# Reordering TensorE's groups of products within an attention block: values behind scores, output product behind projections

### What does this kernel compute?

```python
x = x + xattn0(ctx, layernorm(x), ctx, Wq, Wk, Wv, Wo)         # causal mask, one softmax over 128 keys
x = x + ffn0(layernorm(x), w_gate, w_up, w_down)               # blockwise fp4 quantise + dequantise around 3 linears, 352 wide
x = x + xattn1(layernorm(x), ctx, Wq, Wk, Wv, Wk_ip, Wv_ip, Wo, bo)  # keys 0:77 and 77:128: own weights, own softmax, summed
x = x + moe(layernorm(x), rw1, rb1, rw2, rb2, w1, b1, w2, b2)  # 8 experts, top 2

# each attention:
q = x @ Wq; k = ctx @ Wk; v = ctx @ Wv                         # 16 heads x 64
attn = softmax(q @ k.T * scale)
out = (attn @ v).reshape(B, N, 1024) @ Wo
```

### What does the change do?

TensorE: the values' product and the even step's transposition move directly behind the scores, ahead of the projections q and k. The output product moves from the end of the odd step to the end of the even step, behind the projections. The odd step ends with its transposition. ScalarE: an even step starts with the copies of the heads and of the transposed probabilities, ahead of the copies of q and k; an odd step takes the copy of the probabilities ahead of V's copy and the exponentials. The scaling of rows in the feed-forward slots (`scale_rows`) is done by VectorE for groups 0 to 3, by ScalarE for the others. VectorE: `update_x` moves from the start of the next even step to the odd step, ahead of the inversion of the sums in layer 0 and behind it in layer 1.

```diff
@@ -322,11 +322,11 @@
         WK = [[l0w(1)], [l1w("Wk"), l1w("Wk_ip")]]
         WV = [[l0w(2)], [l1w("Wv"), l1w("Wv_ip")]]
 
-        HEADS_FROM = STEPS
         FFN_FROM, FFN_TO = 2 * STEPS, (NG - 1) * STEPS - 4
 
         D_AT = [(81, 83, 84, 85), (91, 93, 94, 95), (101, 103, 104, 105), (106, 107, 108, 109), (111, 112, 113, 114),
                 (116, 117, 118, 119), (124, 125, 126, 127), (NG * STEPS + 4,)]
+        ACT_ROWS = GROUPS // 2
         BIAS_AT = 98
         ROUTE_FROM = (114, 117, 120, NG * STEPS)
         LIST_AT = ROUTE_FROM[EARLY_U - 1] + 4
@@ -781,6 +781,52 @@
                     if t == 2:
                         ranks(u, False)
 
+            def turn_probs(n, s, first):
+                if (s >= 2 or not first) and s - 2 < STEPS:
+                    pe.wait_ge(SS["probs_ready"], n - 1)
+                    wait_pos(pe, SS["pT_copied"], n - 2)
+                    if d_at(n - 1)["s"] == 7:
+                        pe.wait_ge(SS["loD"], d_at(n - 1)["d"] + 1)
+                    if n - 1 == BIAS_AT:
+                        pe.wait_ge(MS["bias_copied"], 1)
+                    for j in range(HB):
+                        ins = nc.tensor.transpose(ps_pT[:, j * S:(j + 1) * S], probs[s % 2][:, j, :], ident[:, :])
+                    ins.then_inc(SS["pT_ready"], 1)
+
+            def values(n, s, G, first):
+                if s % 2 == 0 and (s >= 4 or not first) and s < STEPS + 4:
+                    mr = G * BLOCKS + (s - 4) // 2
+                    hr = ((s - 4) // 2) % BLOCKS
+                    pe.wait_ge(SS["pT_copied"], n - 2)
+                    pe.wait_ge(SS["v_copied"], mr + 1)
+                    wait_pos(pe, SS["x_updated"], mr)
+                    for bb in range(PAIR):
+                        for t in range(TILES):
+                            for par in range(2):
+                                i = t * 2 + par
+                                ins = nc.tensor.matmul(
+                                    ps_heads[par * HD:(par + 1) * HD, (bb * TILES + t) * S:(bb * TILES + t + 1) * S],
+                                    V[hr % 2][:, bb, i * HD:(i + 1) * HD],
+                                    probsT[(s - 4 + par) % 4][:, t * PAIR + bb, :], start=True, stop=True)
+                    ins.then_inc(SS["heads_ready"], 1)
+
+            def output(s, G, prev, lay, first):
+                if s % 2 == 0 and (s >= 4 or not first) and s < STEPS + 4:
+                    mr = G * BLOCKS + (s - 4) // 2
+                    hr = ((s - 4) // 2) % BLOCKS
+                    lr = prev if s < 4 else lay
+                    pe.wait_ge(SS["heads_copied"], mr + 1)
+                    if first and s == 4:
+                        pe.wait_ge(s_wo0, 16)
+                    if isinstance(G, int) and G == GROUPS and s == 4:
+                        pe.wait_ge(s_small, 16 * 6)
+                    for bb in range(PAIR):
+                        for t in range(TILES):
+                            ins = nc.tensor.matmul(ps_heads[:, bb * D:(bb + 1) * D], headsT[:, bb, t, :],
+                                                   Wo[lr][:, hr * TILES + t, :],
+                                                   start=(t == 0), stop=(t == TILES - 1))
+                    ins.then_inc(SS["out_ready"], 1)
+
             def step(G, g, s, lay, prev, first=False, last=False, nxt=None, f=None, fd=None):
                 n = G * STEPS + s
                 nxt = lay if nxt is None else nxt
@@ -809,6 +855,9 @@
                                                            start=True, stop=True)
                                     if j == HB - 1:
                                         ins.then_inc(SS["scores_ready"], 1)
+                if s % 2 == 0:
+                    values(n, s, G, first)
+                    turn_probs(n, s, first)
                 if f["s"] in (1, 4):
                     slot(**f)
                 if s < STEPS:
@@ -833,51 +882,12 @@
                     slot(**f)
                 for u, t in routes(n):
                     route_mid(u, t)
-
-                if (s >= 2 or not first) and s - 2 < STEPS:
...
+                if s % 2 == 0:
+                    output(s, G, prev, lay, first)
+                else:
+                    turn_probs(n, s, first)
                 if f["s"] == 2:
                     slot(**f)
-
-                if s % 2 == 0 and (s >= 4 or not first) and s < STEPS + 4:
...
-                if s % 2 == 1 and (s >= 5 or not first) and s < STEPS + 4:
...
-                    ins.then_inc(SS["out_ready"], 1)
                 if fd["s"] == 7:
                     pe.wait_ge(SS["xnD"], fd["d"] + 1)
                     pe.wait_ge(SS["pT_copied"], n - 1)
@@ -943,7 +953,7 @@
             def early_slot(s, n, a, c):
                 if s == 2 and n is not None:
                     mean_square(n, 0, fx, "A")
-                if s == 3 and n is not None:
+                if s == 3 and n is not None and n >= ACT_ROWS:
                     scale_rows(n, 0, fx, fx, "A")
                 if s == 4 and c is not None:
                     mean_square(c, 1, fy, "C")
@@ -970,7 +980,7 @@
                     for b in range(PAIR):
                         ins = nc.scalar.activation(silu_h[:, b, :], pf[b][:, 0:FF], ACT.Tanh, scale=0.5)
                     ins.then_inc(SS["tanh"], 1)
-                if s == 4 and c is not None:
+                if s == 4 and c is not None and c >= ACT_ROWS:
                     scale_rows(c, 1, fy, fy, "C")
                 if s == 5 and c is not None:
                     high(c, pf[1], "C")
@@ -1028,8 +1038,9 @@
 
             def step(G, g, s, lay, prev, first=False, last=False, nxt=None, f=None, fd=None):
                 n = G * STEPS + s
-                heads_first = lay == 0 and HEADS_FROM <= n
-                probs_first = s % 2 == 0 and n < ROUTE_FROM[0]
+                if s % 2 == 0:
+                    copy_heads(s, G, first)
+                    copy_probs(n, s, G, first)
                 if s < STEPS:
                     hb, par = s // 2, s % 2
                     m = G * BLOCKS + hb
@@ -1043,11 +1054,8 @@
                 if s < STEPS:
                     if par == 0 and (hb + 1 < BLOCKS or not last):
                         copy_k(m + 1, (hb + 1) % BLOCKS)
-                    if probs_first:
+                    if par == 1:
                         copy_probs(n, s, G, first)
-                    if heads_first and par == 0:
-                        copy_heads(s, G, first)
-                    if par == 1:
                         act.wait_ge(SS["v_ready"], m + 1)
                         wait_pos(act, SS["heads_ready"], m - 1)
                         nc.scalar.activation(V[hb % 2][:, :, :].rearrange("p b d -> p (b d)"),
@@ -1070,10 +1078,8 @@
                 slot(**f)
                 for u, t in routes(n):
                     route_mid(u, t)
-                if not probs_first:
+                if s % 2 == 1 and s >= STEPS:
                     copy_probs(n, s, G, first)
-                if s % 2 == 0 and not heads_first:
-                    copy_heads(s, G, first)
                 if fd["s"] == 7:
                     high(fd["d"], ps_pT, "D")
                 if n == BIAS_AT:
@@ -1191,6 +1197,11 @@
                 nc.vector.scalar_tensor_tensor(out=dst[:, :, :], in0=bc_d(fmean[:, which, :]), scalar=-1.0 / D,
                                                in1=xs, op0=ALU.mult, op1=ALU.add).then_inc(SS["center" + name], 1)
 
+            def scale_rows(g, which, dst, name):
+                dve.wait_ge(SS["rstd" + name], 2 * g + 2)
+                nc.vector.tensor_tensor(dst[:, :, :], dst[:, :, :], bc_d(frstd[:, which, :]),
+                                        ALU.mult).then_inc(SS["xn" + name], 1)
+
             def low(g, bank, name):
                 dve.wait_ge(SS["hi" + name], g + 1)
                 nc.vector.tensor_tensor(xnT_lo[:, bass.ds(g * PAIR, PAIR), :],
@@ -1224,6 +1235,8 @@
                         if a is not None:
                             dve.wait_ge(SS["tA"], a + 1)
                         center(0, fx, x_of(n), "A")
+                    if at == (3, 0) and n < ACT_ROWS:
+                        scale_rows(n, 0, fx, "A")
                     if at == (3, 1):
                         dve.wait_ge(SS["xnA"], n + 1)
                         q_max(q_scale[0], fxv, NX)
@@ -1266,6 +1279,8 @@
                     if at == (4, 0):
                         row_sums(1, x_of(c))
                         center(1, fy, x_of(c), "C")
+                    if at == (4, 3) and c < ACT_ROWS:
+                        scale_rows(c, 1, fy, "C")
                     if at == (5, 3):
                         low(c, pf[1], "C")
                 if d is not None:
@@ -1387,15 +1402,17 @@
                     slot(part=i, **f)
                     slot(part=i, **fd)
 
+                def update(s):
+                    if s % 2 == 1 and (s >= 5 or not first) and s < STEPS + 4:
+                        if s >= 5:
```

(13 more changed lines are left out.)

### What did one profiled run look like?

The page is one execution under the profiler, slowest core; times in us unless marked ns, Lnnn a source line. Parts: engine busy times, 40 slices in busy tenths (PEclk is TensorE's granted clock), DMA queues, the critical chain, the costliest instruction groups (busy, mean ns, idle before and its releaser), DMA issues.

```text
span 667.8 us, 16479 instructions
## 1 busy us (share of the span) xinstructions
PE 611.6 (92%) x5665; PEld 558.8 (84%) x5665; DVE 468.4 (70%) x1219; ACT 475.9 (71%) x1475; POOL 307.4 (46%) x444
## 2 busy tenths in 40 slices
PE   5898999999999999999999999999999879979990
PEld 5787888888888888999989988888888868969990
DVE  6578676585875858878798986876655665555654
ACT  5988999999898986666666766667565354646762
POOL 4365354353433434354445342445265574455550
PEclk9999999999999999999999999999899798998995
DMA  9800000000000000336653020000000032112215
GB/s 220 260 2 1 1 2 2 1 1 3 1 1 2 2 17 1 128 79 128 142 119 74 17 65 1 1 1 2 1 21 25 21 103 57 49 56 62 73 52 197
DMA packets 49626, 33.33 MB, mean 50 GB/s; under 512 B 9524, under 2 KB 46104, under 8 KB 49544
## 3 DMA queue, kind: packets, MB, share of 16 engines
q1 hardware_dynamic: 47272, 27.61, 16.4%
q0 software_dynamic: 2272, 4.67, 2.1%
HBM read 17.64 MB, written 14.63 MB: 48 GB/s over the span
## 4 chain that ended last, share of the span: by engine, by line
PE 56%; ACT 14%; issue 12%; DVE 8%; POOL 7%; DMA 2%; SPq 0%; another core or an unknown queue 0%; POOLq 0%; ACTq 0%; DVEq 0%
ACT scores L1059 8%; PE ps_h L860 7%; PE ps_j L638 6%; PE ps_s L807 6%; PE ps_h L877 5%; PE ph L1794 5%; PE ps_t L845 5%; PE py L1805 5%; PE ps_j L396 4%; PE ps_j L398 3%; PE ps_j L397 3%; POOL probs L1608 3%; POOL xs_scratch L1719 3%; PE pf L668 2%; ACT V L1053 1%
## 5 line engine op out<-in xcount | busy, mean ns | idle before, releaser
L1608 POOL TENSOR_TENSOR probs<-scores,rsums 128x308 f32<-128x308 f32 (+1 forms) x192 | 151.9, 806 | 209.8 <-DVE rsums L1352 209.7
L1059 ACT ACTIVATE scores<-scores,neg_max 128x128 f32<-128x128 f32 x256 | 99.2, 395 | 0.0
L1026 ACT ACTIVATE probsT<-ps_t 128x512 f32<-128x512 f32 x128 | 76.2, 596 | 14.8 <-PE ps_t L845 14.5
L845 PE MATMUL ps_t<-ident,probs 128*128 128x128 f32 x512 | 78.3, 276 | 7.2 <-ACT probsT L1026 4.9
L901 ACT ACTIVATE QT<-ps_j 128x512 f32<-128x512 f32 x64 | 38.0, 594 | 50.3 <-PE ps_j L398 50.3
L860 PE MATMUL ps_h<-probsT,V 128*64 128x128 f32 x1024 | 70.3, 280 | 1.3 <-DVE x_sb L1103 1.2
L877 PE MATMUL ps_h<-Wo,headsT 128*128 128x128 f32 x512 | 69.1, 279 | 2.0 <-ACT headsT L1019 1.9
L845 PEld LDWEIGHTS ps_t<-ident,probs 128*128 128x128 f32 x512 | 59.5, 142 | 11.3 <-POOL probs L1608 6.2
L877 PEld LDWEIGHTS ps_h<-Wo,headsT 128*128 128x128 f32 x512 | 63.2, 194 | 3.4 <-ACT headsT L1019 3.4
L860 PEld LDWEIGHTS ps_h<-probsT,V 128*64 128x64 f32 x1024 | 55.0, 137 | 12.1 <-issue 10.9
L638 PE MATMUL ps_j<-l_hi,st_lo 128*128 128x256 f32 x192 | 60.5, 315 | 1.0 <-ACT QT L901 1.0
(11 more groups left out here) (246 smaller groups left out, 1654.8 us busy)
## 6 DMA issues: line engine op xcount, KB each, us to landing
xs_scratch<-xs SPq DMA_DIRECT2D x8, 1032.0 KB, 7.6
xt<-xs_scratch SPq DMA_DIRECT2D x39, 64.5 KB
w1b<-in_L_ffn_w_dram SPq DMA_DIRECT2D x1, 2048.0 KB, 10.3
big_raw<-in_L_ffn_w_dram SPq DMA_DIRECT2D x8, 256.0 KB
ysum<-y_scratch SPq DMA_DIRECT2D x4, 512.0 KB, 5.3
Wo<-in_L_xattn_Wo_dram SPq DMA_DIRECT2D x2, 512.0 KB, 4.5
out_dram<-x_sb SPq DMA_DIRECT2D x4, 256.0 KB, 2.4
x_sb<-in_x_dram SPq DMA_DIRECT2D x3, 256.0 KB, 9.4
```

The costliest lines, as they stand in the source:

```text
L845: ins = nc.tensor.transpose(ps_pT[:, j * S:(j + 1) * S], probs[s % 2][:, j, :], ident[:, :])
L1026: nc.scalar.activation(probsT[(s - 2) % 4][:, :, :].rearrange("p h s -> p (h s)"), ps_pT[:, :], ACT.Copy).then_inc(SS["pT_copied"], 1)
L1059: ins = nc.scalar.activation(scores[s % 4][:, j, :], scores[s % 4][:, j, :], ACT.Exp, bias=neg_max[:, 0, s % 4, j:j + 1], accum_out=sums[: ...
L1608: ins = nc.gpsimd.tensor_tensor(probs[(s - 1) % 2][:, :, k0:k1], scores[r][:, :, k0:k1], rsums[:, r, i, :].rearrange("p (h a) -> p h a", a ...
```

### How fast was the old version?

| | |
|---|---|
| median of 3 runs | 667.61 us (667.55 to 670.48) |
| the profiled execution | 669.62 us |
| span in its profile | 667.8 us |
| TensorE busy, share of the span | 611.6 us, 92% |
| ScalarE | 475.9 us, 71% |
| VectorE | 468.4 us, 70% |
| GpSimd | 307.4 us, 46% |
| chain that ended last, by engine | PE 56%, ACT 14%, issue 12%, DVE 8%, POOL 7%, DMA 2% |
| mean granted clock of TensorE | 0.971 |

### What was expected?

TensorE was taken to bound layer 1, TensorE and ScalarE together layer 0. With 8 us saved in each and nothing in the tail, 667.6 - 8 - 8 = 651.6 us; predicted 652 us, range 640 to 663.

### Faster or slower?

Run time went up by 1.9%.

The changed kernel takes 681.08 us (median of 9 runs, 679.23 to 684.8) against 669.6 us for the kernel before in the same comparison: a ratio of 1.0192, 95% interval 1.0164 to 1.0219. It is 1.9% slower; 652 us was forecast.

What follows compares the result with a forecast made beforehand.

Steps and rivals of the forecast that it cites:

- each operand that gets tighter has about 1 us of slack: GpSimd's probabilities for the transposition, the last probabilities copy and update of x for the values: about 1 us slack each, by count.
- the waits that it then named: Some steps with feed-forward work were expected to wait for the tighter operands; no size was given.
- almost without idle time from 80 to 540 us: TensorE was read as full in layer 1 (40.00 of 40 us) and busy 57.84 of 60 in layer 0.
- The gain in layer 1: Only TensorE's own time can go: 0.15 to 0.4 us saved in each of 32 blocks, 8 us in all.
- Fewer changes between tile shapes: Changes into and out of scores and values fall from four to three a block, saving 0.15 to 0.4 us each block.
- a step between two small-tile shapes: One of the three tile-shape changes left in a block was taken to lie between two small-tile shapes.
- The gain in layer 0 by ScalarE's order: ScalarE takes heads and transposed probabilities first, so its 5 us idle in 60 can shrink; 8 us expected in layer 0.
- ScalarE's eight scalings of rows: In layer 0, row scaling of 0.70 us leaves ScalarE for VectorE eight times, 5.6 us, so ScalarE can keep up.
- The strongest way to the other side: Transposition behind the scores 0.4 us late in most of 64 blocks, net 0.15 each: some 10 us more, 677 us; slower 0.11.

### Why was the prediction wrong?

A block is two steps, from its scores to the next scores; there are 64, counted from 0. Layer 0 is blocks 0 to 31 and layer 1 the rest; layer 0's feed-forward work runs beside the attention in blocks 8 to 56, the routing steps are 57 to 62.

- **The main cause of the slowdown.** The reordering makes TensorE need two results of VectorE within about 2 us of a block's start: the update of x ahead of the values' product, and the inverted sums (by way of GpSimd's probabilities) ahead of the transposition. VectorE's queue is filled by feed-forward work there, and it delivers late. From 20 to 570 us TensorE's waits for x went from 1.2 to 13.9 us and for the probabilities from 1.7 to 7.4 us. The test was to take work off VectorE, with ScalarE's copy of the transposed probabilities put back behind the router's activation in the routing steps. With the quantisation of h in the feed-forward part left out, the changed kernel runs at 0.9804 of the full kernel before, while the kernel before with the same work left out runs at 0.9947. The work left out is worth 17.3 us to the changed kernel in blocks 8 to 56 (398.7 to 381.35) and 1.8 us to the kernel before (391.0 to 389.2).
- **The step that failed: that each operand that gets tighter has about 1 us of slack.** The prediction gives this as its own count, with no row beside it, and the waits that it then named got no term in its sum. In the block whose products it timed, the update of x landed 1.96 us after the scores began, and in block 44 it landed 1.5 us after; that was harmless while the values started 4.35 and 4.15 us after the scores, and is too late once they are due at 1.09. The change also moves the update up in VectorE's queue, but in block 44 it then landed at 2.19 us and the values waited 1.18 us. Over blocks 8 to 56 TensorE's busy time fell by 8.4 us and its idle time grew by 15.9. Moving update_x alone to the front of the odd step left the time at 683.9 us: its wait fell to 1.7 us and that for the probabilities rose to 21.2. Moving the inversion and the update both to the front, with the copy in the routing steps put back, gave 669.5 us, no gain over the kernel before, with layer 1 (blocks 32 to 56) still 6.3 us longer than before. No order of VectorE's work that was tried freed layer 1; less work did.
- **What the prediction never looked at: the routing steps.** It read TensorE as almost without idle time from 80 to 540 us. Blocks 57 to 62 lie in that stretch, and in the kernel before they already had 4.7 us of idle time and a mean granted clock of 0.91. From step 114 on, ScalarE's early copy of the probabilities makes it wait for the transposition, and the copy of V and the exponentials then stand ahead of the router's activation, for which TensorE's next router product waits up to 2.4 us. Six blocks went from 77.3 to 84.7 us. With that one copy put back behind the router's activation they took 77.5 us, and the kernel 676.6 us. Of the 11.4 us between the two profiles these six blocks are 7.4 us and blocks 8 to 56 are 7.5, and the start gives 3.0 us back. This second cause is as large as what is left of the first after the reordering's gain.
- **The gain in layer 1 was real, and somewhat over-sized.** Fewer changes between tile shapes were put at 0.15 to 0.4 us a block, 8 us in each layer. Blocks of layer 1 in which TensorE has no idle time in either kernel became shorter by 0.09 us (block 45, 8.70 to 8.61) to 0.25 us (block 39, 8.79 to 8.54), and putting one change back cost 0.17 us in another. TensorE's busy time in layer 1's blocks 32 to 56 fell by 4.7 us, 0.19 a block, and in 8 to 56 by 8.4 us, 0.17 a block. The estimate took one of the three changes that stay to be a step between two small-tile shapes; it saves nothing that the rows show, as the scores hold TensorE for 1.09 us in either place.
- **The gain in layer 0 by ScalarE's order.** It came in full only before the feed-forward work: the first eight blocks are 3.0 us shorter. From there TensorE's waits eat it, until VectorE's load is lowered: with the quantisation of h left out in both kernels, the changed one ends layer 0's blocks 7.7 us ahead, near the 8 us forecast. Taking ScalarE's eight scalings of rows off it isn't seen in the time: with them back on ScalarE the kernel took 676.63 us, without 676.55.
- **The strongest way to the other side had the right place, and its number is luck.** It had the transposition find its probabilities 0.4 us late in most of 64 blocks, and came to 677 us, near the measured 681, while slower as a whole got a chance of 0.11. The transposition waited 17 times, 7.4 us in all. The rest of the loss came from the waits for x, larger than these, which were named as a risk and put into no sum, and from the routing steps, which were not named.

What stays open: which of VectorE's operations in layer 1 would have to go or shrink for the reordering to win with the whole computation.

### What carries over to other kernels?

Before a group of products is moved earlier on a full TensorE, read from the trace, in the worst block of the pattern, when each operand lands relative to the new start: an update that lands at 1.5 us is free while its user starts at 4.15 us, and late for one that starts at 1.09. Where two results of one loaded engine are due together, moving one up in its queue can move the wait to the other (here from 13.9 and 7.4 us to 1.7 and 21.2); test by taking work off the engine, with the kernel before as control. And look at every special stage that shares the step function (here the routing steps), as an order that suits the common step can put a wait ahead of the one operation that this stage lives on.

### What did the runs show of the hardware?

Going from 64-row tiles to 64-column tiles directly saved nothing that the rows show: the scores held TensorE for 1.09 us ahead of the values, as ahead of the projections. In block 28 of the changed kernel TensorE waited 1.84 us for x and 0.57 us for the probabilities, and then the granted clock fell for about 4 us:

```profile
214.57:225.06 10.49, 8.08 (x70) 7.51 (x69) 8.00 (x17) 6.91 (x25) 3.33 (x4) 0.84 0.00 1
219.70:223.60 3.90, 3.90 (x23) 3.90 (x22) 3.01 (x5) 2.14 (x6) 1.21 (x2) 0.58 0.00 0
```

The mean of 0.58 over 3.9 us means mostly the lower level, 1.2 GHz. Block 23 had the same two waits at the full clock and took 8.94 us; this one took 10.49, so the lower clock added an estimated 1.5 us to the waits (in the kernel before the two blocks took 6.97 and 7.01 us). The Trainium skill, TensorE: Matmul & The Clock Gate, Part 1, says that the clock follows how busy TensorE has lately been, and that the moment is not tied to the kernel's own start. That one of two like pairs of waits left the clock alone and the other didn't agrees with this.
